# Attention probabilities turned by 32x32 blocks and a trip through DRAM, in a fused AdaLN block

**Profiler page.** The page is one execution under the profiler, slowest core; times in us unless marked ns, Lnnn a source line. Parts: engine busy times, 40 slices in busy tenths (PEclk is TensorE's granted clock), DMA queues, the critical chain, the costliest instruction groups (busy, mean ns, idle before and its releaser), DMA issues. The chain is left out here.

```text
span 1758.1 us, 34255 instructions
## 1 busy us (share of the span) xinstructions
PE 1694.1 (96%) x10744; PEld 1514.0 (86%) x10744; DVE 1196.6 (68%) x2992; ACT 947.4 (54%) x2177; POOL 557.2 (32%) x729
## 2 busy tenths in 40 slices
PE   7899999999999999999999999999999979999997
PEld 5899899989998999899989988999899957777776
DVE  5666766676667666766676667666766677776776
ACT  5555555556555555555565556555555554443333
POOL 3333333233234333332242333333322322222221
PEclk9899999999999999999999999999999999999999
DMA  7100010001000000100010001000000011111101
GB/s 263 61 0 0 1 36 0 0 0 36 0 0 18 18 0 0 36 0 0 0 36 0 0 0 36 0 0 0 25 0 0 0 60 36 45 38 36 36 24 37
DMA packets 28688, 38.54 MB, mean 22 GB/s; under 512 B 1783, under 2 KB 26366, under 8 KB 28414
## 3 DMA queue, kind: packets, MB, share of 16 engines
q1 hardware_dynamic: 28670, 38.31, 6.6%
HBM read 29.92 MB, written 8.39 MB: 22 GB/s over the span
## 5 line engine op out<-in xcount | busy, mean ns | idle before, releaser
L305 POOL TENSOR_SCALAR probs<-probs,inv_sum 128x256 f32<-128x256 f32 (+2 forms) x384 | 177.7, 480 | 683.0 <-DVE inv_sum L538 683.0
L384 ACT ACTIVATE probs<-probs,neg_max 128x256 f32<-128x256 f32 (+3 forms) x512 | 282.7, 554 | 180.1 <-DVE neg_max L531 180.1
L561 DVE TENSOR_TENSOR pt_lo<-psum,pt_hi 128x512 fp32r<-128x512 f32 (+1 forms) x384 | 207.3, 595 | 98.2 <-ACT pt_hi L400 93.6
L400 ACT ACTIVATE pt_hi<-psum 128x512 fp32r<-128x512 f32 (+1 forms) x384 | 174.4, 527 | 110.9 <-PE psum L707 110.9
L531 DVE CUSTOM_DVE_ANT_0 probs<-psum,mask 128x256 f32<-128x256 f32 (+3 forms) x512 | 219.8, 484 | 2.8 <-PE psum L590 2.2
L590 PE MATMUL psum<-ht_hi,ws_hi 128*128 128x512 f32 x512 | 202.5, 395 | 8.1 <-DVE ht_lo L196 8.1
L557 DVE TENSOR_TENSOR v_lo<-psum,v_hi 128x512 fp32r<-128x512 f32 x128 | 88.4, 691 | 167.5 <-ACT v_hi L393 167.5
L590 PE MATMUL psum<-ht_lo,ws_hi 128*128 128x512 f32 x512 | 201.6, 394 | 0.0
L590 PE MATMUL psum<-ht_hi,ws_lo 128*128 128x512 f32 x512 | 200.8, 392 | 0.0
L393 ACT ACTIVATE v_hi<-psum 128x512 fp32r<-128x512 f32 x128 | 76.6, 598 | 192.5 <-PE psum L590 192.5
L590 PE MATMUL psum<-kt_hi,qt_hi 128*128 128x256 f32 (+3 forms) x512 | 175.4, 342 | 1.4 <-DVE kt_lo L470 1.4
(11 more groups left out here) (159 smaller groups left out, 4274.0 us busy)
## 6 DMA issues: line engine op xcount, KB each, us to landing
xin<-in_x SPq DMA_DIRECT2D x8, 512.0 KB, 5.1
xres<-in_x SPq DMA_DIRECT2D x8, 512.0 KB, 4.6
x_dram<-y SPq DMA_DIRECT2D x8, 512.0 KB, 3.3
xin<-x_dram SPq DMA_DIRECT2D x8, 512.0 KB, 3.9
xres<-x_dram SPq DMA_DIRECT2D x8, 512.0 KB, 4.1
wqk<-in_wqk SPq DMA_DIRECT2D x1, 3584.0 KB, 18.3
block_out<-y SPq DMA_DIRECT2D x7, 512.0 KB, 3.2
stage<-in_wv SPq DMA_DIRECT2D x4, 512.0 KB, 10.6
```

Of the source, the lines that this page charges most:

```text
L305: pool.tensor_scalar(row, row, inv_sum[:, odd, t:t + 1], 1.0, ALU.mult, ALU.mult).then_inc(p_norm, 1)
L384: act.activation(row, row, ACT.Exp, bias=neg_max[:, odd, t:t + 1], scale=-1.0, accum_out=row_sum[:, odd, t:t + 1]).then_inc(p_exp, 1)
L400: act.activation(pt[0][:, n * 4 * P:n * 4 * P + T_WIDTH[n]], psum[:, T_BANK[odd][n], 0:T_WIDTH[n]], ACT.Copy).then_inc(t_hi, 1)
L561: dve.tensor_tensor(pt[1][:, at], psum[:, T_BANK[odd][n], 0:T_WIDTH[n]], pt[0][:, at], ALU.subtract).then_inc(t_split, 1)
```

**Old kernel.**

| what | value |
|---|---|
| measured, median of 3 runs | 1759.63 us (1759.57 to 1761.87) |
| the profiled execution's own time | 1760.62 us |
| its span | 1758.1 us |
| TensorE (PE) busy over the span | 1694.1 us (96%) |
| VectorE (DVE) / ScalarE (ACT) / GpSimd (POOL) busy | 1196.6 / 947.4 / 557.2 us |
| stretch 200 to 1200 us, all attention: PE / DVE / ACT / POOL busy | 987.88 / 674.38 / 573.22 / 333.80 us |
| granted TensorE clock in that stretch | 1.00 |
| DMA in that stretch | 3% of 16 engines, 9 GB/s |

**Reference program.**

```python
# x: 8 x 512 x 256, 16 heads of 128, all float32
h = layernorm(x) * (1 + ca) + sa
q, k, v = h @ W_Q, h @ W_K, h @ W_V              # per head, [512, 128] each
scores = q @ k.T / sqrt(128)                     # causal: upper triangle masked
pattern = softmax(scores)                        # [512, 512], lower triangle
out = sum over heads of (pattern @ v) @ W_O
x = x + ga * out
h = layernorm(x) * (1 + cb) + sb
x = x + gb * moe_ffn(h)                          # 6 experts and a shared part, not touched here
```

**Patch.** The transposes on TensorE and their evacuation from PSUM are gone. VectorE transposes the normalized probabilities within 32x32 blocks (five instructions per head) into a buffer `blocks`; one transfer stores it to DRAM (640 KB) and four transfers load it back, each to 32 partitions, so that the blocks stand in their places. ScalarE then rounds all 1,280 columns from SBUF into `pt_hi`, and GpSimd subtracts for `pt_lo`. Weighted values run two heads behind the scores and the projection three. `pt_hi` and `pt_lo` and the layer's input `hts` have two buffers each, `probs` and `blocks` have one. All four row tiles are multiplied on GpSimd. The accumulator is started by the first product of each batch and no longer zeroed by ScalarE. The steps are written out for two batches (32 steps) inside the loop, where two steps were before.

```diff
-S_ORDER = (1, 0, 2, 3)
-Z_BANK = (3, 1)
-QK_BANK = ((4, 5), (0, 2))
-T_BANK = ((1, 2, 0), (3, 4, 5))
+S_ORDER = (3, 2, 0, 1)
+QK_BANK = (3, 4)
+Z_BANK = 5
+T_PIECES = ((3, 0, 3), (3, 3, 1), (2, 0, 3), (0, 0, 1), (1, 0, 2))
...
+        probs = sb("probs", [P, SW])
+        blocks = sb("blocks", [P, QUADS, SLOTS, Q])
+        pt_hi = [sb(f"pt_hi{n}", [P, QUADS, SLOTS, Q], F32R) for n in range(2)]
+        pt_lo = [sb(f"pt_lo{n}", [P, QUADS, SLOTS, Q], F32R) for n in range(2)]
...
+            # sync engine, step i of head h
+                two = h % 2
+                sp.wait_ge(blocks_turned, i * len(T_PIECES) + len(T_PIECES))
+                if not first or h >= 2:
+                    sp.wait_ge(pt_loaded[two], (b * (H // 2) + h // 2) * QUADS * DMA_INC)
+                sp.dma_start(p_dram[two].rearrange("c p n -> p c n"),
+                             blocks[:].rearrange("p c s q -> p c (s q)")).then_inc(blocks_stored, DMA_INC)
+                sp.wait_ge(blocks_stored, i * DMA_INC + DMA_INC)
+                if not first or h >= 2:
+                    sp.wait_ge(z_psum, before)
+                for c in range(QUADS):
+                    sp.dma_start(pt_lo[two][c * Q:(c + 1) * Q].bitcast(F32).rearrange("p r s q -> p r (s q)"),
+                                 p_dram[two, c].rearrange("(r i) n -> i r n", i=Q)).then_inc(pt_loaded[two], DMA_INC)
...
+            # gpsimd, step i
+                alone(pool, sum_inv, i + 1)
+                for t in S_ORDER:
+                    row = probs[:, tile_at(t):tile_at(t + 1)]
+                    pool.tensor_scalar(row, row, inv_sum[:, t:t + 1], 1.0, ALU.mult, ALU.mult).then_inc(p_norm, 1)
+                if not last or h < H - 2:
+                    stage_weights(i + 2, h + 2 if h < H - 1 else 1)
+                if not first or h >= 1:
+                    split_turned(i - 1, 1 - h % 2)      # pt_lo = pt_lo - pt_hi, 1,280 columns
...
+            # scalar, step i: four exponentials, then
+                qk_evacuate(i + 1)
+                round_turned(i - 1, b, h - 1)           # pt_hi = rounded pt_lo, waits for pt_loaded
+                z_evacuate(i - 2)
+                ... values of odd steps
...
+            # vector
+            def turn_blocks(i, t, j, count):
+                dve.wait_ge(p_norm, i * NT + S_ORDER.index(t) + 1)
+                at = tile_at(t) + j * P
+                first = slot_of(t, j)
+                dve.transpose(blocks[:, :, first:first + 3 * (count - 1) + 1:3, :].rearrange("p c j q -> p j c q"),
+                              probs[:, at:at + count * P].rearrange("p (j c q) -> p j c q", c=QUADS, q=Q))\
+                   .then_inc(blocks_turned, 1)
+            # step i: four masks, one reciprocal, then
+                    qk_lo(i + 1, 0)
+                    dve.wait_ge(blocks_stored, i * DMA_INC)
+                for k, piece in enumerate(T_PIECES):
+                    turn_blocks(i, *piece)
+                    if k == 1 and more:
+                        qk_lo(i + 1, 1)
+                    z_lo(i - 2)
...
+            # tensor, step i
+                scores(i, h, b, first)
+                queries_keys(i + 1, n)
+                project(i - 3, (h - 3) % H)
+                weighted_values(i - 2, h % 2)           # waits for pt_split of head i-2
+                if h % 2:
+                    values(i, h // 2, n)
...
-            def transposes(i, odd):
-                ...
```

More of the change, by code:

```diff
@@ L76, in attention_layer @@
     SW = tile_at(NT)
+    SLOTS = SW // P
     HEADS = B * H
@@ L143, in attention_layer @@
         gate_copied = sem("gate_copied")
-        wv_hi = sem("wv_hi")
+        wv_hi = [sem(f"wv_hi{k}") for k in range(CHUNKS)]
         wv_split = [sem(f"wv_split{k}") for k in range(CHUNKS)]
-        wo_hi = sem("wo_hi")
+        wo_hi = [sem(f"wo_hi{k}") for k in range(CHUNKS)]
         wo_split = [sem(f"wo_split{k}") for k in range(CHUNKS)]
@@ L168, in attention_layer @@
         p_norm = sem("p_norm")
[L169 to L172, removed]
+        blocks_turned = sem("blocks_turned")
+        blocks_stored = sem("blocks_stored")
+        pt_loaded = [sem(f"pt_loaded{n}") for n in range(2)]
+        pt_rounded = sem("pt_rounded")
+        pt_split = sem("pt_split")
         z_psum = sem("z_psum")
@@ L184, in attention_layer, with walk, batch @@
         pick = wo_flat[0][0:B, (CHUNKS - 1) * CHUNK:(CHUNKS - 1) * CHUNK + B * P].rearrange("b (n p) -> b n p", n=B)
+        gates8_parts = [wo_flat[1][0:B, (CHUNKS - 1) * CHUNK + n * 2 * D:(CHUNKS - 1) * CHUNK + (n + 1) * 2 * D]
+                        for n in range(2)]
         acc = psum[:, ACC_BANK:ACC_BANK + 2, :].rearrange("p k (t n) -> p (k t) n", t=2)
         def weights_lo(eng, k, hi, parts, split):
-            eng.wait_ge(hi, k + 1)
+            eng.wait_ge(hi[k], 1)
             at = slice(k * CHUNK, (k + 1) * CHUNK)
             eng.tensor_tensor(parts[1][:, at], stage[:, at], parts[0][:, at], ALU.subtract).then_inc(split[k], 1)
[L193 to L217, removed]
+        def walk(eng, step, tail):
+            def batch(k, b, n, at, **ends):
+                for h in range(H):
+                    step(k * (2 * H) + (at + h), h, b, n, before=k * (2 * H) + (at + h - 1) if h else b * H - 1, **ends)
+            batch(0, 0, 0, 0, first=True)
+            with eng.Fori(0, (B - 2) // 2) as k:
+                for n in (1, 0):
+                    batch(k, k * 2 + (2 - n), n, (2 - n) * H)
+            batch(0, B - 1, 1, HEADS - H, last=True)
             tail()
@@ L229, in _ @@
             sp.dma_start(wmod[:, :, 2 * D:], wmod_v[:, :, 2 * D:]).then_inc(wmod_rest_loaded, DMA_INC)
-            sp.dma_start(stage[:, 0:CHUNK], wv_d[:, 0:CHUNK]).then_inc(wv_loaded[0], DMA_INC)
-            for k in range(1, CHUNKS):
+            for k in range(CHUNKS):
                 sp.dma_start(stage[:, k * CHUNK:(k + 1) * CHUNK], wv_d[:, k * CHUNK:(k + 1) * CHUNK])\
@@ L235, in _ @@
             sp.dma_start(wqk[:, H, :], wqk_d[:, 0, :]).then_inc(wqk_rest_loaded, DMA_INC)
[L236 to L263, removed]
@@ L264, in _, with step @@
-            sp.dma_start(rows(x1, B - 1), y[:]).then_inc(y_free, DMA_INC)
+            def step(i, h, b, n, before, first=False, last=False):
+                two = h % 2
[10 more added lines that the diff above has]
+                                 p_dram[two, c].rearrange("(r i) n -> i r n", i=Q)).then_inc(pt_loaded[two], DMA_INC)
+                if h == XIN_AT:
+                    sp.wait_ge(ln_psum, b * DC + DC)
+                    if last:
+                        sp.wait_ge(y_free, 2 * DMA_INC)
+                    sp.dma_start(xin[:], rows(x1, 0) if last else rows(x, b + 1)).then_inc(x_loaded, DMA_INC)
+                if h == STORE_AT:
+                    if first:
+                        sp.wait_ge(g8_ready, 1)
+                    else:
+                        sp.wait_ge(x1_ready, b)
+                        sp.dma_start(rows(x1, b - 1), y[:]).then_inc(y_free, DMA_INC)
+                    sp.dma_start(xres[:], rows(x, b)).then_inc(xres_loaded, DMA_INC)
+                if first:
+                    for k in range(CHUNKS):
+                        if h == WV_AT[k] + 1:
+                            sp.wait_ge(wv_split[k], 1)
+                            sp.dma_start(stage[:, k * CHUNK:(k + 1) * CHUNK], wo_d[:, k * CHUNK:(k + 1) * CHUNK])\
+                              .then_inc(wo_loaded[k], DMA_INC)
+                    if h == H - 1:
+                        for k in range(CHUNKS):
+                            sp.wait_ge(wo_split[k], 1)
+                        sp.dma_start(stage[:, 0:up_d.shape[1]], up_d).then_inc(up_loaded, DMA_INC)
+                if last and h == STORE_AT + 1:
+                    for dst, src in small:
+                        sp.dma_start(dst, src).then_inc(small_loaded, DMA_INC)
@@ L266, in _, with tail @@
+            def tail():
+                sp.wait_ge(x1_ready, B)
+                sp.dma_start(rows(x1, B - 1), y[:]).then_inc(y_free, DMA_INC)
+            walk(sp, step, tail)
         @block.gpsimd
@@ L290, in stage_weights, with split_turned @@
                 pool.tensor_tensor(ws[1][:], src, ws[0][:], ALU.subtract).then_inc(w_staged, 1)
+            def split_turned(i, two):
+                alone(pool, pt_rounded, i + 1)
+                flat = [part[:].rearrange("p r s q -> p (r s q)") for part in (pt_hi[two], pt_lo[two])]
+                pool.tensor_tensor(flat[1], flat[1].bitcast(F32), flat[0], ALU.subtract).then_inc(pt_split, 1)
             layer_norm_rstd(0)
@@ L294, in _ @@
             stage_weights(0, 0)
-            ht_split_lo(pool, 0, 1)
+            pool.wait_ge(ht_hi, 1)
+            pool.tensor_tensor(hts[0][1][:, 1, :], ht32[:, 1, :], hts[0][0][:, 1, :], ALU.subtract).then_inc(ht_split, 1)
             stage_weights(1, 1)
[L298 to L308, removed]
-                if first:
[L310 to L328, removed]
```

(227 more changed lines are left out.)

242 lines of the change are left out of this document (108 added, 134 removed).

**Predicted.** The prediction took TensorE to set the attention layer's pace, with some waits, at 9.8 us per head: 1759.6 less 115 us (0.9 x 128) plus 12 us of drain gave about 1657 us, range 1612 to 1745.

**After the run.** The edit saved 4.5% of the run time.

The changed kernel takes 1678.1 us (median, 1675.1 to 1686.8) against 1759.6 us before: a ratio of 0.9545, 95% interval 0.9507 to 0.9583, or 81.5 us less. That is inside the range of 1612 to 1745 us and 21 us above the point forecast.

A forecast was written before the change was run, and what follows sets the result against it.

The forecast's parts named there:

- The main cause: Attention layer: ten transposes per head leave TensorE, which sets the pace; 1.1 us per head, 141 us in all.
- The costs of the moved work: Per head: GpSimd from 3.6 to about 7.4 us, VectorE's block transposes 1.5 to 2.5, ScalarE near 6.5; all have room.
- the wait that eats the gain: ScalarE waits for the trip's return before the next head's exponentials; 9.8 us per head instead of TensorE's 9.6.
- the trip through DRAM: Store and reload of 640 KB per head: about 4 us out and 5 us back, 9 us in all.
- a loop of 18.8 us over two steps: Rounding, z and v, exponentials, inverse and multiplying, last transpose, trip and hops: 18.8 us, 9.4 per head.
- TensorE's own 9.6 us: A step of TensorE alone in the attention layer, without the ten transposes: 9.6 us against 10.7 us per head before.
- the drain: Behind the last head, trip, rounding and subtraction give back 10 to 15 us of the gain.

**Why the prediction was right in its direction and size, and which term was off.**

**The main cause was forecast.** The kernel became faster because ten transposes of 128x128 per head left TensorE, the engine that sets the pace of the attention layer. The forecast priced them at 1.1 us per head from the timeline, 141 us in all. Putting ten such instructions per head back into the changed kernel, ahead of the weighted values and with all else as the change has it, took it from 1678 to 1808 us: 129 us, and 1.10 us per head in a steady pair of steps. The same run gives the other side: everything else in the change costs 48 us (1808.0 against 1760.1 us). The net is the 81.5 us measured.

**The costs of the moved work were right.** GpSimd's subtraction of 1,280 columns took 2.95 us (forecast 3.2), ScalarE's rounding 1.27 us (1.5), VectorE's block transposes five instructions of 415 ns, 2.1 us per head (1.5 to 2.5). None of these engines became the bound: over the span they are 60%, 55% and 67% busy. The transposes ran from 270 ns for 128 columns to 565 ns for 384, or 1.15 ns per further column, against 1.03 for the masks (285 ns for 128, 682 ns for 512). The Trainium skill (Vector Engine (DVE) Microarchitecture Reference, "The reshape front-end and per-opcode configuration") says that the 32x32 transpose is pipelined to sustain one element per cycle and lane; the trace agrees roughly, in that a further column costs a block transpose about a tenth more than it costs the masks.

**The step that failed is the wait that eats the gain.** The forecast let the trip through DRAM close a loop of 18.8 us over two steps and charged 0.2 us per head for it, against TensorE's own 9.6 us, so 0.9 us per head and 115 us in all would be won. Two things were off. The trip took about 8 us instead of 9: the store was issued at 806.39, the loads at 809.48, and the rounding that waits for them began at 814.33. And in the steady steps TensorE, which sets the pace, did not wait for it: ScalarE was 2.00 us late for it and then still waited 0.76 us for TensorE. With transfers of 40 KB in place of 640 and 160 KB, which leaves out most of the probabilities, the kernel gained only 7.9 us and its steady pair stayed at 19.8 us. The Trainium skill (DMA: Bandwidth & Descriptors, "Rules for kernel authors") advises to issue a transfer early and wait for it late, so that its fixed cost overlaps compute; this case agrees, as weighted values two heads behind hid nearly all of a trip of 8 us behind steps of 10.

**What stood there instead was a wait for two PSUM banks.** Every odd step ends with the values in two banks, and the next head's scores are written into the same two. In a steady pair TensorE stopped 0.72 us for the last half to be rounded (0.60 us) and subtracted (0.69 us), and with the slow start around the stop lost 0.97 us; in all there were 61 such waits and 51.7 us. The steady pair adds up: its twenty transposes are worth 2.2 us by the run with them put back, 0.97 us of that goes into the wait, and 1.2 us is left, as measured (21.03 to 19.79). Choosing the scores' banks by the parity of the step, with the full transfers kept, removed these waits, brought the steady pair to 18.80 us, which is TensorE's own work, and took the kernel to 1637.6 us, 41 us better than the change; the six batches in the middle then gained 0.97 us per head. Moving the scores to other banks in all steps gave only 7.8 us, since a wait like it arose behind the even steps. The change gives the values banks 1 and 2 and the scores banks 0, 1 and 2, where the kernel before had two sets of banks for odd and even steps, and waited for both halves only in front of the last row tile of the next scores, with the ten transposes in between: there the halves were ready at 803.44 and asked for at 804.23. The forecast didn't look at this, and its sum took for granted that TensorE waits only where a loop of other engines is longer than its own work. How much is the banks and how much is where the wait stands, isn't shown: the change waits for both halves before a row tile that needs only the first.

**Smaller terms.** The steady gain was 0.62 us per head where 0.9 was forecast. That the total still came within 21 us of the forecast is partly luck, since a gain that was left out of the sum made up for part of this: the first batch alone gave 20.5 us, 10.6 us more than 16 heads at that rate. In figures: 0.28 us too little in each of 128 heads is 36 us, the first batch gives 11 back and the drain 4, and 21 are left. In the first batch the changed kernel spreads the splitting of the weights over the first steps instead of doing it all in the first; the first step lasts 8.5 us instead of 28.1. A cost was left out too. The steps are now written out for two batches in each turn of the loop over the six middle batches, and at its two turns back, at 515.4 and 840.0 us, TensorE stood still for 2.5 us for nothing that the profile shows; those steps lasted 14.6 and 14.4 us instead of 11.3. The kernel before has no such stop; what TensorE waited for is not shown. The drain behind the last head cost 7.9 us, below the forecast 10 to 15.

**What stays open.** The two partial runs, other banks alone and short transfers alone, each gave about 8 us, and together 25.6. Why together more than the sum is only read from the traces: the steady pair is 19.8 us in all three, but with both edits the pairs that carry the next batch's layer norm take 19.7 to 19.9 us as well, where they take 20.1 to 21.5 us in the changed kernel. The scores' wait for both halves of the values, moved behind the tile that needs only the first, wasn't tried. Nor was a short trip with banks by parity. There ScalarE waits for the loads for 76.6 us of the 700 from 400 to 1100 us, where it waited 45.3 us in the changed kernel, so the trip may be next; but TensorE's waits for what ScalarE makes after that rounding (`z_lo` and `ht`) are 11.4 us each over the whole kernel, so 23 us is about the most that these two waits can give back (an estimate). The share of the first batch was only read from the traces, not tested.

**What to carry to other kernels.**

Work taken from the pacing engine is paid out only up to the next wait in its own stream. After a price for the removed work, list for each group of products which engine must have emptied its bank, and how long before the group starts that bank was filled: a bank filled immediately before costs what the work in between doesn't cover of its evacuation, however idle the other engines are. Work that is taken away may have been part of that cover. See to it that each wait asks only for the bank that the next product is written to. A long transfer that is waited for one or two steps later may cost next to nothing, so ask who waits for it, not how long it takes.

**What the runs showed of the hardware that was not expected.**

In the timeline the issues of the four 160 KB loads occupied the sync engine's queue for 1.7 to 2.2 us, about a quarter of the whole trip. Cutting the data to a sixteenth of the store and a quarter of the loads took their landing times only to about half: 3.1 to 1.5 us and 3.0 to 1.7 us.

The matmuls that read `pt_hi` and `pt_lo` in runs of 32 columns, four dimensions instead of two, took nearly what they took before: 323, 324 and 324 ns in the mean, against 319, 322 and 321 ns.
